# Seven half-size products for each pair of tiles in the time-step product, blocks 3 to 7

## What was changed

In blocks 3 to 7 the time-step product of two output tiles (256 rows, 2048 deep, 512 columns) is taken as a 2x2 product of halves with seven products in place of eight: halves of the output rows, of the depth (even and odd channel chunks) and of the columns (the two sequences). Each of the seven has 8 matmuls of 256 columns. In phase 0 VectorE forms four half-tile sums of the weights for each pair, which are stored in `s_f` (16 tiles); a later phase loads 28 tiles for this stage in place of 16. GpSimd forms four combinations of `u` for each pair of chunks (`u_forms`), ScalarE copies the first product out of PSUM (`q_copy`), and VectorE adds the products up (`q_add`) ahead of softplus. The FF quarters are placed ahead of pairs 2, 3 and 4 and behind pair 7. The order of the U stage stays as it was.

```diff
+def phase_tiles(ph):
+    out = []
+    for tag, j in plain_tiles():
+        if ph >= 2 and tag == "D":
+            continue
+        if ph >= 2 and (tag, j) == ("A", 0):
+            out += [("Q", e) for e in range(28)]
+        out.append((tag, j))
+        if ph == 0 and tag == "D" and j % 2 == 1:
+            out += [("S", j - 1), ("S", j)]
+    return out
...
+            def q_product(it, p, i):
+                u, x = q_pair(it, p), 7 * q_pair(it, p)
+                if i == 1:
+                    if p == 0:
+                        e.wait_ge(v_conv, 32 * it + 32)
+                    else:
+                        e.wait_ge(a_s1, u - 1)
+                elif p > 0 and i in (2, 3, 5):
+                    e.wait_ge(v_q, 4 * (u - 1) + {2: 1, 3: 3, 5: 4}[i])
+                d, k = p // 2, {1: 0, 2: 0, 3: 1, 6: 1, 5: 2, 7: 2, 4: 3}[i]
+                n = N[it - 1, "Q", 7 * d + (k if p % 2 == 0 or k == 3 else 4 + k)]
+                if i in (1, 3, 5) or (i == 4 and p % 2 == 0):
+                    wait_weights(e, n)
+                half = {1: 0, 2: 1, 3: 0, 6: 1, 5: 0, 7: 1, 4: p % 2}[i]
+                w = wslot(n)[:, half * HT:(half + 1) * HT]
+                dst = bank(q_bank(p, i))[:, Q_HALF[i] * T:(Q_HALF[i] + 1) * T]
+                src, o = {1: (ud[it], 0), 2: (ud[it], 2 * T), 3: (ud[it], 3 * T),
+                          5: (act[1], 0), 7: (act[1], T),
+                          6: (act[1], 2 * T), 4: (act[1], 3 * T)}[i]
+                for k in range(8):
+                    if p == 0 and i < 4:
+                        e.wait_ge(a_u, 16 * it + 2 * k + (1 if i == 1 else 2))
+                    elif p == 0 and i == 6:
+                        e.wait_ge(g_t, 8 * (it - 3) + k + 1)
+                    c = e.matmul(dst, w[:, k * 128:(k + 1) * 128],
+                                 src[:, k * 2 * NW + o:k * 2 * NW + o + T],
+                                 start=(k == 0), stop=(k == 7))
+                c.then_inc(pe_q, 1)
...
-                    if ph > 1 and m in (2, 5, 8, 11):
-                        h_tile(it - 1, m // 3)
...
-                    if ph > 1 and m in (3, 6, 9, 12):
-                        ff_tile(it - 1, m // 3 - 1)
...
+                for p in range(8 if ph >= 2 else 0):
+                    if p in (2, 3, 4):
+                        ff_tile(it - 1, p - 2)
+                    if p in (1, 2, 3, 5):
+                        h_tile(it - 1, (1, 2, 3, 5).index(p))
+                    for i in Q_ORDER:
+                        q_product(it, p, i)
+                if ph >= 2:
+                    ff_tile(it - 1, 3)
...
+            def forms(p):
+                a, b = (wslot(N[0, "D", 2 * p + i]) for i in (0, 1))
+                c, d = (wslot(N[0, "S", 2 * p + i]) for i in (0, 1))
+                for x in (("D", 2 * p), ("D", 2 * p + 1)):
+                    wait_weights(e, N[0, x[0], x[1]])
+                for i in (0, 1):
+                    wait_free(e, N[0, "S", 2 * p + i])
+                s1, s3, s2, s4 = d[:, 0:HT], d[:, HT:2048], c[:, HT:2048], c[:, 0:HT]
+                e.tensor_tensor(s1, b[:, 0:HT], b[:, HT:2048], op=ALU.add).then_inc(v_form, 1)
+                e.tensor_tensor(s3, a[:, 0:HT], b[:, 0:HT],
+                                op=ALU.subtract).then_inc(v_form, 1)
+                e.wait_ge(v_form, 4 * p + 1)
+                e.tensor_tensor(s2, s1, a[:, 0:HT], op=ALU.subtract).then_inc(v_form, 1)
+                e.wait_ge(v_form, 4 * p + 3)
+                e.tensor_tensor(s4, a[:, HT:2048], s2, op=ALU.subtract).then_inc(v_form, 1)
+            def q_add(it, p, i):
+                u = q_pair(it, p)
+                f, uv = q_sums(p), q_uv(p)
+                e.wait_ge(pe_q, 7 * u + (4, 6, 7, 6)[i - 1])
+                if i == 1:
+                    e.wait_ge(a_s1, u + 1)
+                    if p >= 2:
+                        e.wait_ge(a_ln, u - 1)
+                    elif p == 0:
+                        e.wait_ge(a_u, 16 * it + 16)
+                    e.tensor_tensor(f[:, 0:2 * T], bank(q_bank(p, 2)), twice(q_s1(p)),
+                                    op=ALU.add).then_inc(v_q, 1)
+                elif i == 2:
+                    e.wait_ge(v_q, 4 * u + 1)
+                    e.tensor_tensor(uv, bank(q_bank(p, 5)), twice(f[:, 0:T]),
+                                    op=ALU.add).then_inc(v_q, 1)
+                elif i == 3:
+                    e.wait_ge(v_q, 4 * u + 2)
+                    e.tensor_tensor(f[:, 2 * T:4 * T], bank(q_bank(p, 3)), uv,
+                                    op=ALU.add).then_inc(v_q, 1)
+                else:
+                    e.tensor_tensor(f[:, 4 * T:5 * T], bank(q_bank(p, 5))[:, 0:T], uv[:, T:2 * T],
+                                    op=ALU.add).then_inc(v_q, 1)
...
-                        ff_stats(it - 1, g)
-                        o_sum(it - 1, g)
+                    for p in range(8):
+                        if p in (2, 3, 4):
+                            ff_stats(it - 1, p - 2)
+                        q_add(it, p, 1)
+                        q_add(it, p, 2)
+                        q_add(it, p, 3)
+                        q_add(it, p, 4)
+                        if p in (2, 3, 4):
+                            o_sum(it - 1, p - 2)
...
+            def q_copy(it, p):
+                u = q_pair(it, p)
+                e.wait_ge(pe_q, 7 * u + 1)
+                if p >= 2:
+                    e.wait_ge(v_q, 4 * (u - 2) + 1)
+                elif p == 0:
+                    e.wait_ge(a_u, 16 * it + 16)
+                e.activation(q_s1(p), bank(q_bank(p, 1))[:, 0:T],
+                             AF.Identity).then_inc(a_s1, 1)
+            def q_softplus(it, p):
+                u = q_pair(it, p)
+                f = q_sums(p)[:, T:5 * T]
+                e.wait_ge(v_q, 4 * u + 4)
+                e.activation(f, f, AF.Exp).then_inc(a_ex, 1)
+                e.wait_ge(a_ex, u + 1)
+                e.activation(dl[it][:, 2 * p * NW:(2 * p + 2) * NW], f, AF.Ln,
+                             bias=1.0).then_inc(a_ln, 1)
...
+                for p in range(9 if ph >= 2 else 0):
+                    if p in (1, 2, 3, 5):
+                        h_turned(it - 1, (1, 2, 3, 5).index(p))
+                    if p < 8:
+                        q_copy(it, p)
+                    if p > 0:
+                        q_softplus(it, p - 1)
+                    if p in (1, 3):
+                        h_norm(it - 1, 2 + p // 3)
+                    if p in (3, 4, 5):
+                        ff_norm(it - 1, p - 3)
+                if ph >= 2:
+                    ff_norm(it - 1, 3)
...
+            def u_forms(it, j):
+                g = 8 * (it - 3) + j
+                x = ud[it][:, 2 * j * NW:(2 * j + 2) * NW].rearrange("p (s t) -> p s t", s=4)
+                t = act[1][:, 2 * j * NW:(2 * j + 2) * NW]
+                e.wait_ge(a_u, 16 * it + 2 * j + 2)
+                e.tensor_tensor(t[:, 0:2 * T].rearrange("p (s t) -> p s t", s=2),
+                                x[:, 1:4:2, :], x[:, 0:2, :],
+                                op=ALU.subtract).then_inc(g_q, 1)
+                e.wait_ge(g_q, 2 * g + 1)
+                e.tensor_tensor(t[:, 2 * T:3 * T], t[:, T:2 * T], x[:, 0, :],
+                                op=ALU.add).then_inc(g_q, 1)
+                e.wait_ge(g_q, 2 * g + 2)
+                e.tensor_tensor(t[:, 3 * T:4 * T], x[:, 2, :], t[:, 2 * T:3 * T],
+                                op=ALU.subtract).then_inc(g_t, 1)
...
+                    for g in range(4):
+                        norm(2, c + g)
+                        norm(3, c + g)
+                        u_forms(it, 2 * g)
+                        u_forms(it, 2 * g + 1)
...
+            def load_w(n):
+                ph, tag, j = TILES[n]
+                wait_free(e, n)
+                if ph == 1:
+                    stored(tag, j)
+                if tag != "Q":
+                    e.dma_start(wslot(n), s_w[OLD[tag, j]]).then_inc(w_in[n % NR], 16)
+                    return
+                d, k = divmod(j, 7)
+                p = 2 * d + (0 if k < 4 else 1)
+                if k == 3:
+                    a = OLD["D", 2 * p + 1]
+                    e.dma_start(wslot(n).rearrange("p (i c) -> p i c", i=2),
+                                s_w[a:a + 3:2, :, HT:2048].rearrange("i p c -> p i c")
+                                ).then_inc(w_in[n % NR], 16)
+                elif k in (0, 4):
+                    e.dma_start(wslot(n), s_w[OLD["D", 2 * p]]).then_inc(w_in[n % NR], 16)
+                else:
+                    f = 2 * p + (k + 3) % 4 % 2
+                    if ph == 2:
+                        stored("S", f)
+                    e.dma_start(wslot(n), s_f[f]).then_inc(w_in[n % NR], 16)
```

More of the change, by code:

```diff
@@ L30 @@
 NPH = NIT - 1
+HT = 1024
 XAPP = [(), (0, 1), (2, 3), (), (4,), (5,), (6,), (7,)]
@@ L58, in units, with plain_tiles @@
     return [(m, it) for m in range(16) for it in blocks(ph)]
-def is_a(i):
```

(140 more changed lines are left out.)

144 lines of the change are left out of this document (54 added, 90 removed).

## What the kernel has to compute

```python
def attn(x, W_in, conv_w, conv_b, W_dt, A_proj, B_proj, C_proj, W_out):
    u, z = split(layernorm(x) @ W_in.T)                    # 1024 -> 2 x 2048
    u = silu(conv3(u, conv_w) + conv_b)
    delta = softplus(u @ W_dt.T)                           # the time-step product, 2048 x 2048
    dA = exp(delta @ (-exp(A_proj)).T)
    dBu = (delta @ B_proj.T) * u
    # over time: xs = dA * xs + dBu ; ds = ds + u * xs
    return ((xs_all @ C_proj) * z * ds_all) @ W_out.T
x = x + layernorm(attn(layernorm(x), ...))
x = x + layernorm(layernorm(x) @ W[idx] + b[idx])          # the FF product, 1024 x 1024
```

## Where the time went without the edit

| | |
|---|---|
| time, median of 3 runs | 2615.65 us (2614.35 to 2618.23) |
| profiled execution, slowest core | span 2614.4 us (the cores: 2610.3 to 2614.4) |
| TensorE (PE) busy | 2582.5 us, 99% |
| VectorE (DVE) busy | 1288.8 us, 49% |
| ScalarE (ACT) busy | 578.5 us, 22% |
| GpSimd (POOL) busy | 356.5 us, 14% |
| chain that ended last | PE 96% of the span |
| granted TensorE clock, mean | 0.998 to 0.999 on every core |
| DMA engines, 80 to 190 us | busy 0.93, 223 GB/s |

### Its profile

One profiled execution on the slowest core, in us unless ns is written; L12 is line 12 of the kernel. 1 busy time (PEld: TensorE's weight loads), 2 busy tenths in 40 slices (PEclk: granted clock), 3 DMA queues, 4 the chain that ended last, 5 costly groups with the idle time before them and its releaser, 6 DMA issues.

```text
span 2614.4 us, 37482 instructions; the slowest of 8 cores (2610.3 to 2614.4 us)
## 1 busy us (share of the span) xinstructions
PE 2582.5 (99%) x13168; PEld 1272.3 (49%) x13168; DVE 1288.8 (49%) x1962; ACT 578.5 (22%) x838; POOL 356.5 (14%) x756
## 2 busy tenths in 40 slices
PE   7999999999999999999999999999999999999998
PEld 5544444446444455444554445544455444554443
DVE  6305564326347544375444745447453564545624
ACT  6542210004321014300142002420024100241002
POOL 2101111102112101120011200012001120001102
PEclk9999999999999999999999999999999999999999
DMA  8987759953435743557435573355733557244440
GB/s 203 219 221 186 194 142 196 199 128 87 156 135 177 199 142 103 183 169 208 134 101 183 167 223 108 121 177 164 231 103 116 185 153 236 95 130 161 152 154 33
DMA packets 119817, 416.69 MB, mean 159 GB/s; under 512 B 16340, under 2 KB 16340, under 8 KB 117588
## 3 DMA queue, kind: packets, MB, share of 16 engines
q1 hardware_dynamic: 106820, 373.93, 44.6%
q0 software_dynamic: 12816, 40.38, 10.5%
HBM read 395.35 MB, written 58.74 MB: 174 GB/s over the span
## 4 chain that ended last, share of the span: by engine, by line
PE 96%; DMA 1%; DVE 1%; ACT 1%; issue 1%; POOL 0%; SPq 0%; DVEq 0%; ACTq 0%; POOLq 0%
PE ps L589 17%; PE ps L629 17%; PE ps L603 17%; PE ps L616 16%; PE ps L642 9%; PE ps L443 9%; PE ps L554 7%; PE ps L489 4%; DMA wr<-s_w 1%; PE ps L472 1%; PE ps L509 1%; DMA act<-x 0%; DVE xs L819 0%; ACT xs L1235 0%; DVE xs L822 0%
## 5 line engine op out<-in xcount | busy, mean ns | idle before, releaser
L589 PE MATMUL ps<-act,wr 128*128 128x512 bf16 x2048 | 451.1, 379 | 0.0
L629 PE MATMUL ps<-act,wr 128*128 128x512 bf16 x1792 | 399.0, 379 | 0.0
L603 PE MATMUL ps<-act,wr 128*128 128x512 bf16 x1536 | 347.2, 379 | 0.5 <-DMA wr<-s_w 0.5
L616 PE MATMUL ps<-act,wr 128*128 128x512 bf16 x1536 | 347.2, 379 | 0.0
L589 PEld LDWEIGHTS ps<-act,wr 128*128 128x128 bf16 x2048 | 199.5, 98 | 235.2 <-issue 0.5
L968 DVE TENSOR_TENSOR db<-ps,act 128x512 f32<-128x512 f32 x128 | 88.4, 691 | 389.2 <-PE ps L616 389.2
L629 PEld LDWEIGHTS ps<-act,wr 128*128 128x128 bf16 x1792 | 175.0, 98 | 211.5
L616 PEld LDWEIGHTS ps<-act,wr 128*128 128x128 bf16 x1536 | 150.3, 98 | 181.2
L603 PEld LDWEIGHTS ps<-act,wr 128*128 128x128 bf16 x1536 | 150.0, 98 | 181.0 <-issue 1.0
L642 PE MATMUL ps<-xnT,wr 128*128 128x512 bf16 x1024 | 233.9, 380 | 0.0
L554 PE MATMUL ps<-xnT,wr 128*128 128x258 bf16 x2000 | 229.9, 273 | 3.5 <-DVE xs L822 3.0
(11 more groups left out here) (126 smaller groups left out, 2202.1 us busy)
## 6 DMA issues: line engine op xcount, KB each, us to landing
wr<-s_w SPq DMA_DIRECT2D x480, 512.0 KB, 3.4
s_w<-wr SPq DMA_DIRECT2D x80, 512.0 KB, 7.7
wr<-wst POOLq DMA_DIRECT2D x64, 512.0 KB, 9.5
h<-x SPq DMA_DIRECT2D x32, 512.0 KB, 5.0
o<-h SPq DMA_DIRECT2D x31, 512.0 KB, 4.9
h<-wst SPq DMA_DIRECT2D x11, 1024.0 KB, 6.4
x<-x SPq DMA_DIRECT2D x22, 512.0 KB, 5.7
x<-xt SPq DMA_DIRECT2D x40, 256.0 KB, 5.8
```

The source lines that it names most:

```text
L589: i = e.matmul(bank(dt_bank(it, m)), wt(n, k), mt(ud[it], k), start=(k == 0), stop=(k == 15))
L603: i = e.matmul(bank(A_BANK[j % 3]), wt(n, k), mt(dl[it], k), start=(k == 0), stop=(k == 15))
L616: i = e.matmul(bank(B_BANK[j % 3]), wt(n, k), mt(dl[it], k), start=(k == 0), stop=(k == 15))
L629: i = e.matmul(bank(A_BANK[c_ring(it, m)]), wt(n, k), mt(xh[it], k), start=(k == 0), stop=(k == 15))
```

## Forecast, written ahead of the run

The prediction took TensorE, busy for 99% of the span, to bound the kernel. Its terms, -28 saved, +23 convolution wait, +25 FF quarters and +5 phase 0, summed to +25 us: 2639 us, range 2600 to 2665.

## Measured

The edit cost 4.4% of the run time.

The kernel with the change took 2735.05 us (median) against 2616.94 us; the ratio of the two is 1.0438, with a 95% interval from 1.0408 to 1.0467. The forecast was 2639 us, in a range from 2600 to 2665. The direction was right, and the time was 70 us above the top of the range.

The account below looks back on a forecast made before the run.

Parts of the forecast that it names:

- The saving: Time-step product on TensorE, blocks 3 to 7: a pair of tiles takes 6.4 us, not 7.1; 28 us saved in all.
- The wait ahead of the first product: Start of each block's products: pair 0 waits until the block's convolution is done, about 4.7 us a block, 23 us in all.
- The FF quarters: Products' stage: quarter 2 waits for quarter 1's statistics, late sums hold up pairs 5 and 6; 3 to 7 us a block, 25 in all.
- Phase 0: Writing 16 more half-megabyte tiles, with DMA engines 0.93 busy, costs some 5 us of weight waits.

## Review

### Why the prediction was right in direction and too small

The main cause of the loss is the order of work in the queues of the engines that TensorE waits for. TensorE bounded the kernel at 99% busy, and in the new time-step stage and ahead of it it waited for VectorE: 19.4 us of waits and 3.8 us of matmuls at half clock behind them in each of five blocks (of 256 time steps each), against 5.9 us saved by the seven products, and 15 us more in the first phases, where the weight sums are formed and stored. With three orders changed (GpSimd's normalizing constants ahead of its combinations of `u`, the four quarters of the FF product two pairs of tiles apart and not one, and the output projection's fourth quarter behind the last chunk of the U stage) and no arithmetic changed, the kernel fell from 1.0438 to 1.0053 of the time before.

*The saving.* The forecast priced a pair of tiles at 6.4 us in place of 7.1, 5.6 us a block and 28 in all. The balance of a block gives 5.9 us, as what is left once waits and clock are taken off. Right.

*The wait ahead of the first product.* The first product of a block needs the last taps of the convolution. The wait for them was forecast at 4.7 us a block, the time by which the taps ended after U in the kernel before. It was 8.0 us. The step that failed is that VectorE would end the taps as early as before. GpSimd's new combinations stood in its queue in front of the constant that VectorE's projection sum needs, and waited there for ScalarE. VectorE was idle for 2.9 us at each of three quarters, and the taps came later with it. With only that order mended, the wait was 5.2 us, near the 4.7 of the forecast.

The Trainium skill says (Perfetto Trace Analysis, Tensor Engine Instruction (MATMUL, LD_WEIGHTS)) that the execution queues of ScalarE, VectorE and GpSimd are strictly first in, first out. The trace agrees: the constant's operands were there at 992.1 us, and it began at 996.66, behind the combinations.

*The projection's waits.* The forecast had none. TensorE takes the projection in four quarters within the U stage, and two of them waited 2.0 us each for the sum of a quarter before, 20 us in all, from the same cause; these waits went with the same edit. The forecast looked at the products' stage and left out what the change put into the U stage ahead of it, on an engine that was 14% busy.

*The FF quarters.* The forecast was that the third FF quarter waits behind a queue on ScalarE and VectorE: over 8 us of work against 5.5 us of products, 3 to 7 us a block, 25 us in all, with later pairs held up by late sums. Measured were 2.9 us at that quarter and 4.5 us at the sums, 7.4 a block and 37 in all. The mechanism was right and the size just above its bounds; the queue also had a copy on ScalarE that waited for TensorE's transposes, which the forecast did not have. With the quarters two pairs apart both waits were gone, and a block took 8.7 us less.

*The clock.* The forecast priced waits by their length alone. Behind the 8.0 us wait and the 2.9 us wait TensorE's granted clock stood at 0.5 for a time, 1.2 GHz in place of 2.4, and the matmuls in it took 2.1 and 1.7 us longer: 19 us over five blocks. The step that failed is the sum, which lacked this term.

*Phase 0.* Forecast were 5 us of weight waits on DMA engines that were 0.93 busy. On the slowest core the weight waits were 11.0 us, block 3 began 15.4 us late, and phase 1, the block ahead of it, 19 us late. The step that failed is again a queue: the slots for weight loads had been released by TensorE, and now waited for VectorE's weight sums and for stores. With no weight sums formed or stored, phase 1 began as early as before the change.

The terms that were forecast came to 25 us net. Those missed are 16 us more ahead of the products, 20 us at the projection, 19 us of half clock, 12 us at the FF quarters and sums, and 10 us in the first phases, 77 us together. That makes 102 of the 107 us by which the profiled execution grew; block 6, which took 6 us more than the others with 4.2 us of waits for weights in it, is most of what is left. The medians lie 118 us apart, as the profiled execution was the shortest.

What stays open is whether the change pays at all when phase 0 is cheap too: with all three orders and no weight sums six of the eight cores ended 2597.5 to 2604.3 us after their start (the kernel before: 2610.3 to 2614.4), but the ratio, 0.9988 to 1.0069, does not settle it, and that kernel computes products of other weights.

### What to carry to other kernels

When a change adds work to an engine that is mostly idle, look at what stands behind that work in its program order, and who waits for it; here sets of `u` combinations of 2.8 us each, on an engine that was 14% busy, cost 6.7 us a block by their place alone, more than the 5.9 us that the seven products saved. Where the bounding engine's work gets shorter, keep independent work of it (here the projection's last quarter) for the places where others have to catch up. That move was not run alone: all three orders together took 21.4 us off block 3, the other two by themselves 6.7 and 8.7, so some 6 us are left for it if they add up. Then look at every block again, not one: with the large waits gone, VectorE's work on the FF bias, which only the last block has, cost TensorE a new wait of 5.7 us. And price a wait of TensorE with the slower matmuls behind it: 8.0 us of wait ahead of the products cost 10.1.

### What the runs showed of the hardware

In the kernel with the change the half clock did not follow every wait of TensorE. Behind 2.6 us at the products' sums and 2.0 us at the projection in block 3 the granted clock stood at 1.00 (8 products of 256 columns took 1.03 us), while behind 2.9 us at the FF quarter it fell, and 15 matmuls took 5.08 us where they had taken 3.40.

A third level of the granted clock was met in the kernel with all three orders changed and no weight sums. These are windows of core 6 (us, then the busy time and count of PE, its weight loads, DVE, ACT and POOL, the granted clock, the DMA share and GB/s):

```profile
2150.00:2290.00 140.00, 136.56 (x784) 76.66 (x792) 73.07 (x117) 26.45 (x38) 29.33 (x48) 1.00 0.49 162
2320.00:2470.00 150.00, 149.06 (x691) 75.38 (x701) 77.65 (x110) 24.73 (x35) 18.30 (x36) 0.82 0.51 164
```

TensorE was busy throughout, and the granted clock was 0.82 in the second window on cores 6 and 7, and 1.00 on cores 4 and 5 of the same die. The Trainium skill (TensorE: Matmul & The Clock Gate, Part 1: The HAM clock gate) tells of a limiter that takes a whole die to 13/16 of the clock once three of its cores run dense matmuls, and advises to budget for it. Here the level agrees (0.81 from 2310 to 2460 us on both cores), but it came on two cores; and in the profiled execution of the kernel before all eight cores were 98 to 99% busy with matmuls at a mean granted clock of 0.998 to 0.999. So in that execution the load alone did not bring the level on, and the measurement decides. What brings it on is not shown.
